# Dense mixtures in two woven stages, and routed mixtures in four woven streams

## The edit

It computes only the two chosen experts of each token. The groups lie in 4 sets of 4. Queries of all experts are still formed, written to memory, and the two chosen ones of each token gathered by indirect DMA; scores, softmax and context are made for these two. The context rows are scattered by indirect DMA into a region of memory for each expert, at a slot that a running count gives. When a set is complete, an expert stage takes tiles of 128 rows of one expert (at most 30 tiles a set), multiplies them by that expert's output matrix, which is loaded for each tile, and stores the rows; they are gathered back for each group, weighted and added. The feed-forward mixture goes the same way: scatter, at most 38 tiles a set with both matrices loaded for each, store, gather. The splitting into high and low parts is gone; all products are plain 32-bit.

The program of each engine is written as four streams of pieces (T tokens, A attention, M attention mixture, Z expert stage), put in one order that is the same for all engines and comes from a list of assumed lengths and lags; where several pieces are ready, A goes before M, before T, before Z. The loop is gone: all 16 groups are written out.

```diff
+SETS = [4, 4, 4, 4]
+def pairs_of(s, experts):
+    return -(-((2 * SETS[s] * GT + experts * (TILE - 1)) // TILE) // 2)
 ...
+def woven_order():
 ...
+        open_ = [(r, stream) for stream in "AMTZ" if at[stream] < len(pieces[stream])
+                 for r in [ready(stream)] if r is not None]
 ...
+        now = [stream for r, stream in open_ if r <= clock]
+        stream = now[0] if now else min(open_)[1]
 ...
+def weave(tokens, attention, mixture, experts):
+    streams = {"T": (None for g in range(G) for _ in tokens(g)),
+               "A": (None for g in range(G) for _ in attention(g)),
+               "M": (None for g in range(G) for _ in mixture(g)),
+               "Z": (None for s in range(NSET) for _ in experts(s))}
+    for name in ORDER:
+        next(streams[name])
 ...
 # TensorE: the feed-forward units of before
-                            for c in range(DC):
-                                mm(p_up[:, 0:GT], w1_hi[:, e, c, :], xn2_hi[:, c, :], start=(c == 0), stop=False)
-                                mm(p_up[:, 0:GT], w1_lo[:, e, c, :], xn2_hi[:, c, :], start=False, stop=False)
-                                last = mm(p_up[:, 0:GT], w1_hi[:, e, c, :], xn2_lo[:, c, :],
-                                          start=False, stop=(c == DC - 1))
 ...
 # TensorE: a feed-forward tile of after (three pieces for a pair of tiles)
+                        pe.wait_ge(x_tile_in[k].sem, 16 * (sum(len(range(k, 2 * f, 4)) for f in FPAIRS[:s]) + i // 4 + 1))
 ...
+                            last = turned(zb[i % 2][:, c * TILE:(c + 1) * TILE], x_tile[:, k, c * 128:(c + 1) * 128], ident[:, :])
 ...
+                        pe.wait_ge(w_tile_in[k].sem, 16 * (sum(len(range(k, 2 * f, 4)) for f in FPAIRS[:s]) + i // 4 + 1))
+                        for c in range(DC):
+                            last = mm(zb[i % 2][:, 2 * TILE:3 * TILE], w_tile[:, k, c * FH:(c + 1) * FH], xT_tile[:, i % 2, c, :],
+                                      start=(c == 0), stop=(c == DC - 1))
 ...
+                        mm(zb[i % 2][:, 0:D], hid[:, i % 2, :], w_tile[:, k, DC * FH:DC * FH + D],
+                           start=True, stop=True).then_inc(yf_ps.sem, 1)
 ...
 # TensorE: a context tile of after
+                        turned(zb[i % 2][:, 0:TILE], c_tile[:, k, :], ident[:, :]).then_inc(cT_ps.sem, 1)
 ...
+                        mm(zb[i % 2][:, TILE:TILE + D], cT_tile[:, i % 2, :], o_tile[:, k, 0:D],
+                           start=True, stop=True).then_inc(ya_ps.sem, 1)
 ...
 # GpSimd: the chosen queries of a group (6 transfers), its context rows to the experts (6)
+                pool.wait_ge(q_out.sem, q_out.at(g + 1, 0))
 ...
+                for t in range(NT):
+                    for k in range(2):
+                        P.indirect_dma_start(
+                            out=qg[:, t, k, :], out_offset=None, in_=q_dram[g % 2].ap(),
+                            in_offset=bass.IndirectOffsetOnAxis(ap=q_rows[:, 2 * t + k:2 * t + k + 1], axis=0)
+                        ).then_inc(qg_in.sem, 16)
 ...
+                pool.wait_ge(slota_dve.sem, g + 1)
+                pool.wait_ge(rows_act.sem, rows_act.at(g, 2))
+                for t in range(NT):
+                    for k in range(2):
+                        P.indirect_dma_start(
+                            out=c_dram[SET_OF[g]].ap(),
+                            out_offset=bass.IndirectOffsetOnAxis(ap=ra["rows"][:, 2 * t + k:2 * t + k + 1], axis=0),
+                            in_=ctx_rows[:, k, t, :], in_offset=None).then_inc(c_out.sem, 16)
 ...
 # GpSimd: the softmax subtraction of attention, in the same queue
+                    pool.wait_ge(s1_max.sem, s1_max.at(g, 2 * b + c + 1))
+                    P.tensor_tensor(s1[:, b % 2, c], s1[:, b % 2, c], s1max[:, b % 2, c].unsqueeze(2).broadcast_to((PT, NP, T)),
+                                    ALU.subtract).then_inc(s1_sub.sem, 1)
```

More of the change, by code:

```diff
@@ L49 @@
 BIG = 1e30
[L50 to L58, removed]
+QW = EA * HD
+HALF = QW // 2
+TILE = 128
+REGION = 2048
+SETS = [4, 4, 4, 4]
+FIRST = [sum(SETS[:s]) for s in range(len(SETS))]
@@ new lines, in z_pieces, with ready @@
+def z_pieces(s):
+    return ([(0, 12)] + [p for _ in range(APAIRS[s]) for p in ((0.3, 1.5), (0.9, 1.5))]
+            + [p for _ in range(SETS[s]) for p in ((0, 5), (0, 5), (0.7, 3), (1.2, 2), (0.6, 5))]
+            + [(0, 15)] + [p for _ in range(FPAIRS[s]) for p in ((0.5, 1.5), (0.9, 1.5), (0.9, 1))]
+            + [p for _ in range(SETS[s]) for p in ((0, 4), (0, 4))])
+def woven_order():
+    pieces = {"T": [(g, i, *p) for g in range(G) for i, p in enumerate(T_PIECES)],
+              "A": [(g, i, *p) for g in range(G) for i, p in enumerate(A_PIECES)],
+              "M": [(g, i, *p) for g in range(G) for i, p in enumerate(M_PIECES)],
+              "Z": [(s, i, *p) for s in range(NSET) for i, p in enumerate(z_pieces(s))]}
+    at = dict.fromkeys(pieces, 0)
+    ended = dict.fromkeys(pieces, 0.0)
+    when = {}
+    def ready(stream):
+        n, i, _, lag = pieces[stream][at[stream]]
+        start = ended[stream] + lag
+        need = []
+        if stream == "T" and i == 0 and n >= 1:
+            need = [("A", n - 1, 0, 0)]
+        elif stream == "T" and i >= 7 and n >= 1:
+            need = [("A", n - 1, 11, 1)]
+        elif stream == "A" and i == 0:
+            need = [("T", n, len(T_PIECES) - 1, 3)]
+        elif stream == "A" and i == len(A_PIECES) - 1 and n >= 1:
+            need = [("M", n - 1, 0, 0)]
+        elif stream == "M" and i == 0:
+            need = [("A", n, len(A_PIECES) - 1, 2)]
+        elif stream == "Z" and i == 0:
+            need = [("M", FIRST[n] + SETS[n] - 1, len(M_PIECES) - 1, 3)]
+        for other, m, j, wait in need:
+            if (other, m, j) not in when:
+                return None
+            start = max(start, when[other, m, j] + wait)
+        return start
+    clock, order = 0.0, []
+    while True:
+        open_ = [(r, stream) for stream in "AMTZ" if at[stream] < len(pieces[stream])
+                 for r in [ready(stream)] if r is not None]
+        if not open_:
+            break
+        now = [stream for r, stream in open_ if r <= clock]
+        stream = now[0] if now else min(open_)[1]
+        start = max(clock, ready(stream))
+        n, i, cost, _ = pieces[stream][at[stream]]
+        if cost:
+            clock = start + cost
+        ended[stream] = when[stream, n, i] = start + cost
+        at[stream] += 1
+        order.append(stream)
+    return "".join(order)
@@ L61 @@
+ORDER = woven_order()
 class Signal:
@@ L67, in at @@
     def at(self, g, n):
-        return g * self.per + n
+        return max(0, g * self.per + n)
+def weave(tokens, attention, mixture, experts):
[5 more added lines that the diff above has]
+        next(streams[name])
+    for name in streams:
+        assert next(streams[name], "end") == "end", name
 def build(nc, A, out):
@@ L144, in build @@
+        qg = sb("qg", [TT, NT, 2, HD])
+        qT = sb("qT", [128, 2, GT])
         krel = sb("krel", [128, NB, KW])
         v2 = sb("v2", [T, NB, HD])
[L146 to L155, removed]
@@ L168, in build @@
[L168 to L175, removed]
@@ L200, in build @@
[L200 to L212, removed]
+        p2 = sb("p2", [T, NB * 2, T])
@@ new lines, in build @@
+        ranka_ps = signal("ranka_ps")
+        ranka_dve = signal("ranka_dve")
+        slota_dve = signal("slota_dve")
+        qT_ps = signal("qT_ps", 2)
+        qT_act = signal("qT_act", 2)
+        sr_ps = signal("sr_ps", NB)
+        sr_act = signal("sr_act", 2)
+        sr_dve = signal("sr_dve", 2)
+        rel_out = [signal(f"rel_out{h}", 16) for h in range(2)]
+        rel_in = [signal(f"rel_in{h}", 16) for h in range(2)]
+        p2_sub = signal("p2_sub", 2)
+        p2_exp = signal("p2_exp", 2)
@@ new lines, in build @@
+        p2_dve = signal("p2_dve", 2)
+        p2T_ps = signal("p2T_ps", 2)
+        p2T_act = signal("p2T_act", 2)
+        ctx_ps = signal("ctx_ps", 2)
+        ctx_act = signal("ctx_act", 2)
+        rows_ps = signal("rows_ps", 2)
+        rows_act = signal("rows_act", 2)
+        c_out = signal("c_out", 16 * 2 * NT)
+        pada_dve = signal("pada_dve")
+        pada_out = signal("pada_out", 16 * (EA + 1))
+        plana_dve = signal("plana_dve")
+        backa_dve = signal("backa_dve")
+        c_in = [signal(f"c_in{i}", 16) for i in range(4)]
@@ new lines, in build @@
+        o_in = [signal(f"o_in{i}", 16) for i in range(4)]
+        cT_ps = signal("cT_ps")
+        cT_act = signal("cT_act")
+        ya_ps = signal("ya_ps")
+        ya_dve = signal("ya_dve")
+        ya_out = [signal(f"ya_out{i}", 16) for i in range(4)]
+        kept_in = signal("kept_in", 16)
+        goa_in = signal("goa_in", 16 * 2 * NT)
+        x2_dve = signal("x2_dve")
+        z_var = signal("z_var")
+        z_pow = signal("z_pow")
+        x2n_dve = signal("x2n_dve")
+        xn2T_ps = signal("xn2T_ps", DC)
@@ new lines, in build @@
```

(200 more changed lines are left out.)

2083 lines of the change are left out of this document (1115 added, 968 removed).

## The program it belongs to

```python
h = silu(patches @ W1 + b1) @ W2 + b2                  # 768 -> 256 -> 256
h = concatenate([h, txt], axis=1)                      # 81 tokens
h = h + attn(layernorm(h))                             # 16 heads of 16, ALiBi, causal
h = h + ffn(layernorm(h))

def ffn(src):
    xn = layer_norm(src, ln1_w, ln1_b)
    x = src + moa(xn)
    return x + moe(layer_norm(x, ln2_w, ln2_b))

def moa(x):                                            # 8 experts, 2 of them per token, HD = 128
    gates = topk_gates(x @ gate_w, 2)                  # softmax over the 2 best logits, 0 elsewhere
    q = (einsum('bsd,edh->bseh', x, q_w) + q_b) * HD ** -0.5
    k, v = x @ k_w + k_b, x @ v_w + v_b                # shared by the experts
    scores = einsum('bqeh,bkh->beqk', q, k) + relative(q, rel_table)
    ctx = einsum('beqk,bkh->bqeh', softmax(scores), v)
    return einsum('bqeh,ehd,bqe->bqd', ctx, o_w, gates) + gates @ o_b

def moe(x):                                            # 16 experts, 2 of them per token, FH = 128
    gates = topk_gates(x @ ff_gate_w, 2)
    h = relu(einsum('bsd,edh->bseh', x, w1) + b1)
    return einsum('bseh,ehd,bse->bsd', h, w2, gates) + gates @ b2
```

## Baseline

| what | value |
|---|---|
| time, median of 3 runs | 2213.46 us (2210.15 to 2222.11) |
| profiled execution: its time / its span | 2225.74 us / 2223.9 us |
| TensorE: busy, instructions | 2115.5 us (95%), 13376 |
| sum over its groups of matmuls by line | about 2,747 us |
| the six groups of expert products, L494, L495, L496, L505, L507, L508 | 195.2 + 166.2 + 166.4 + 189.2 + 163.9 + 164.2 = 1,045 us |
| gate broadcast L489; output bias L719 | 82.6 us; 32.5 us |
| VectorE, ScalarE, GpSimd: busy | 1136.8 us (51%), 945.6 us (43%), 579.8 us (26%) |
| mean granted TensorE clock | 0.944 |
| chain that ended last | TensorE 68%, issue 15%, VectorE 8%, GpSimd 4%, DMA 2% |
| DMA moved | 69.24 MB, mean 31 GB/s |

### One profiled run, no edit

One profiled execution on the slowest core, in us unless ns is written; L12 is line 12 of the kernel. 1 busy time (PEld: TensorE's weight loads), 2 busy tenths in 40 slices (PEclk: granted clock), 3 DMA queues, 4 the chain that ended last, 5 costly groups with the idle time before them and its releaser, 6 DMA issues.

```text
span 2223.9 us, 37959 instructions
## 1 busy us (share of the span) xinstructions
PE 2115.5 (95%) x13376; PEld 1769.0 (80%) x13376; DVE 1136.8 (51%) x2993; ACT 945.6 (43%) x2225; POOL 579.8 (26%) x598
## 2 busy tenths in 40 slices
PE   6889999999999999999999999999999999999988
PEld 5769788787877878788787877878788787887866
DVE  3355554644546355553644656355553654546453
ACT  2234534434444344534444444444534445344433
POOL 2022231421323223231331323123231322313222
PEclk8788999989999899999999999899999999999998
DMA  3220201002020020200102020020200102010010
GB/s 124 80 52 1 57 10 43 24 1 60 7 57 10 1 60 7 57 10 22 45 1 59 8 57 10 1 60 7 57 10 16 51 1 57 10 42 11 1 49 10
DMA packets 115368, 69.24 MB, mean 31 GB/s; under 512 B 66269, under 2 KB 110438, under 8 KB 114834
## 3 DMA queue, kind: packets, MB, share of 16 engines
q1 hardware_dynamic: 113298, 61.58, 10.5%
q10 hardware_dynamic: 1920, 5.31, 0.7%
HBM read 34.69 MB, written 32.18 MB: 30 GB/s over the span
## 4 chain that ended last, share of the span: by engine, by line
PE 68%; issue 15%; DVE 8%; POOL 4%; DMA 2%; ACT 1%; SPq 1%; DVEq 0%; POOLq 0%; ACTq 0%
PE pa L718 6%; PE pa L551 6%; PE pa L574 5%; PE pa L643 5%; PE pa L659 5%; PE p_up L494 4%; PE pa L563 3%; PE pa L457 3%; PE p_acc L505 2%; PE p_up L496 2%; PE p_up L495 2%; PE p_acc L508 2%; PE p_acc L507 2%; PE pa L605 2%; PE pa L469 2%
## 5 line engine op out<-in xcount | busy, mean ns | idle before, releaser
L830 ACT ACTIVATE hid_hi<-gated 128x324 fp32r<-128x324 f32 x256 | 121.0, 473 | 438.4 <-PE p_acc L508 380.2
L1033 POOL TENSOR_TENSOR w_lo<-ff_w,w_hi 128x256 fp32r<-128x256 f32 x256 | 194.3, 761 | 375.8 <-ACT w_hi L835 375.6
L1215 DVE SCALAR_TENSOR_TENSOR gated<-p_up,ff_b,gate 128x324 f32<-128x324 f32 x256 | 141.3, 552 | 226.0 <-PE p_up L496 222.7
L1047 POOL TENSOR_TENSOR scores_room<-scores_room,s2max 108x486 f32<-108x486 f32 x128 | 128.0, 1000 | 307.7 <-DVE s2max L1272 307.7
L494 PE MATMUL p_up<-xn_hi,w_hi 128*128 128x324 f32 x512 | 195.2, 381 | 8.9 <-DVE gated L1215 8.8
L551 PE MATMUL pa<-qeT,sr 128*108 128x81 f32 x1536 | 180.4, 277 | 17.1 <-issue 14.5
L551 PEld LDWEIGHTS pa<-qeT,sr 128*108 128x108 f32 x1536 | 171.0, 192 | 25.7 <-issue 22.5
L505 PE MATMUL p_acc<-hid_hi,w_hi 128*128 128x324 f32 x512 | 189.2, 370 | 2.3 <-POOL w_lo L1033 0.5
L1068 POOL TENSOR_TENSOR sr<-sr,scores_room 108x486 f32<-108x486 f32 x48 | 63.9, 1331 | 448.6 <-DMA scores_room<-rel_scratch 448.6
L718 PE MATMUL pa<-moa_ow,ctxT 128*108 128x256 f32 x768 | 175.2, 381 | 0.5 <-ACT ctxT L936 0.5
L496 PE MATMUL p_up<-xn_lo,w_hi 128*128 128x324 f32 x512 | 166.4, 325 | 0.0
(11 more groups left out here) (171 smaller groups left out, 4301.0 us busy)
## 6 DMA issues: line engine op xcount, KB each, us to landing
rel_scratch<-sr SPq DMA_DIRECT2D x64, 407.5 KB
xT<-x_in SPq DMA_DIRECT2D x16, 588.0 KB, 3.8
scores_room<-rel_scratch SPq DMA_DIRECT2D x128, 51.3 KB
out<-src ACTq DMA_DIRECT2D x16, 324.0 KB
scores_room<-rel_scratch SPq DMA_DIRECT2D x128, 34.2 KB
scores_room<-rel_scratch SPq DMA_DIRECT2D x128, 17.1 KB
hT<-txt_in SPq DMA_DIRECT2D x32, 64.0 KB, 2.0
gated<-ff_w_in SPq DMA_DIRECT2D x16, 128.0 KB, 2.2
```

The lines of the kernel that those rows point to most:

```text
L1033: nc.gpsimd.tensor_tensor(w2_lo[:, e % 2, :], ff_w2[:, e, :], w2_hi[:, e % 2, :].bitcast(F32), ALU.subtract).then_inc(w2lo_pool.sem, 1)
```

## Forecast, written ahead of the run

The prediction took the tensor engine to bound the kernel: 1,480 us for the woven part plus 300 us for the lone last set gave 1,780 us, range 1,560 to 2,060 us with 8 chances in 10.

## Timing with the edit

The kernel now needs 27.2% more time.

The changed kernel takes 2818.95 us (2817.19 to 2826.15) against 2216.41 us in the same runs: a ratio of 1.2725 (1.2681 to 1.277), slower by 27%. The profiled execution took 2818.1 us, its span is 2816.3 us.

A forecast was written before the change was run, and what follows sets the result against it.

The forecast's parts named there:

- 1,480 us woven: Part where experts run among the other streams: 1,260 us of tensor work at a busy share of 0.85, so 1,480 us.
- 300 us alone: Last set's experts, with nothing to hide under: 34 tile pairs and eight gather-and-gate chains, 300 us together.
- The tensor engine bounds the kernel: Whole kernel before: TensorE busy 146 of 150 us at clock 0.95, so work removed counts if it stays fed.
- 0.77 of their times by line: TensorE lines overlap, sum 2,747 us against 2,115 busy; so net -1,020 us by lines is taken as -785 busy.
- 1,330: Tensor work left in the changed kernel after the net saving of 785 us busy: about 1,330 us.
- 34 tile pairs at 3 to 5 us: Tiles of the lone last set's expert stage, one part of its 300 us.
- eight gather-and-gate chains of 15 to 25 us: Gathering and gating in the lone last set's expert stage, the other part of its 300 us.
- A woven set: Expert sets before the last: counted inside the woven part's 1,480 us, with no separate cost given for a set.
- The other side: GpSimd's queue: 584 indirect transfers at 3 us make 2,030 us, delay softmax subtractions, end near 2,330 us; slower had chance 0.10.
- the 860 us reckoned at that price: GpSimd's load with each indirect transfer at 1.0 us, including the 278 that stay: about 860 us.
- 120 and 152: Added TensorE tiles: 120 context tiles at 1.1 us, 136 us, and 152 feed-forward tiles at 2.5 us, 376 us, by lines.

## Afterwards

### Why the prediction was wrong

It forecast 1,780 us, faster; the kernel takes 2,819 us against 2,216 us. The main cause: the routed experts add far more time than leaving out dense ones won in the kernel before. With all expert stages put behind everything else, the streams of tokens, attention and mixture ended at 1,503 us and each of the four expert stages took 400 us; so of the changed kernel's 2,816 us the experts add 1,313 us. In the kernel before, leaving out 13 of the 16 dense feed-forward experts on all engines won only 42 us of 2,221. (The expert stages also hold the output products of the attention mixture, which that run left dense; these had 208 us by lines before, and what they were worth in time was not tried.) In the two terms of the prediction's sum, 1,480 us woven and 300 us alone became 1,755 and 1,061 us: the step that failed by most is that only the last set's experts would run alone.

- **The tensor engine bounds the kernel, so what the change takes off it counts.** For the dense feed-forward this step failed. TensorE was busy 95% of the time before, yet taking out two thirds of the feed-forward matmuls left the time at 2,232 us (2,220 in the same runs for the kernel before), and nearly emptying them gave 2,269 us (2,222). Two things gave it back: the granted clock fell from 0.94 to 0.82 and 0.80, and the matmuls that were not touched took longer (in the same 1,830 us they kept TensorE busy for 1,448 instead of 1,247 us with the products nearly emptied); and waits that the feed-forward had filled came open (TensorE idle for 214 instead of 54 us with 13 experts gone). The Trainium skill, "Trainium Kernel Development and Optimization", section Performance Expectations, calls matmul busy time a bad metric for how close a kernel is to roofline, because matmuls are pipelined. The runs agree: 95% busy went with almost no time to win from fewer feed-forward matmuls. Of the clock the Trainium skill says, in "TensorE: Matmul & The Clock Gate", Part 1, that "the default state is throttled, and activity releases the throttle"; the rows agree at both ends, 0.96 with the dense products and 0.50 in a stretch of 158 us with TensorE busy for 16.

- **The dense matmuls were worth 0.77 of their times by line.** Mis-sized as well. In the kernel before, where the granted clock is 1.00 (1,000.5 to 1,002.5 us), they start 0.15 us apart although each record is 0.31 us long (TensorE in order of time: start us, us):

```profile
1001.17 0.31 PE L496 MATMUL p_up<-xn_lo,w_hi 128*128 128x324 f32 x1
1001.32 0.31 PE L494 MATMUL p_up<-xn_hi,w_hi 128*128 128x324 f32 x1
1001.47 0.31 PE L495 MATMUL p_up<-xn_hi,w_lo 128*128 128x324 f32 x1
```

  One factor for all lines took too much off for these: the lines of their two banks add to 1,117 us and kept TensorE busy for 333 + 352 us (0.61), those of bank `pa`, with nearly all other work, to 1,522 us for 1,479 (0.97). Tensor busy time after is 1,638 us, not 1,330, and at a mean clock of 0.73, not 0.94.

- **The woven part takes 1,480 us, and only the last set's experts have nothing to hide under: 300 us.** The number 1,480 came out near a measured one by luck and for other work: tokens, attention and mixture alone take 1,503 us. The experts were not hidden in it. They come last in the order, so set 0 is stretched over ten groups, and only 1.33 of the four sets stand ahead of the end of the mixture; after it, 1,061 us run with nothing beside them. The prediction gave no count of the order for this. With the experts first in the order instead, the kernel took 2,604 us, 215 us less: the order is a part of the loss of 603 us, and not the largest.

- **What a lone stage costs was reckoned at 300 us; it is 400.** Both of its terms are above their ranges: 34 tile pairs at 3 to 5 us were 32 pairs in 192 us, 6.0 each; eight gather-and-gate chains of 15 to 25 us took 208 us, 26 each. It is a chain through memory: gather, normalise, gate, scatter, tiles with two loads each, store, gather. Of 400 us TensorE works 125. With the six gathers of the next group moved ahead of this group's six scatters a group's turn fell from 33.1 to 18.8 us and the kernel took 2,702 us, so that part is a matter of the chain and not of how much is moved; for the tiles no run separates the two. The Trainium skill gives, in "DMA: Bandwidth & Descriptors", section Anatomy of one DMA, a fixed cost of about 2 us for a transfer issued through GpSimd, most of it completion. The gathers of the expert stage took 2.8 us here from the start of the issuing instruction to landing, somewhat more; the transfers of zeros took 2.2 to 2.4.

- **A woven set was taken as nearly free.** By differences it costs 184 us (with 1.33 sets in the weave instead of none, 287 us were won, 216 a set of 400) to 236 us (with 1.31 more, 215 us won, 164 a set). A single woven set of four groups so costs more than 13 dense feed-forward experts did in all 16 groups of the kernel before.

- **The other side, GpSimd at 3 us for each of 584 indirect transfers, 2,330 us.** Not what happened: they take 1.0 us each, 1.3 us from start to start, and GpSimd's 843 us lie beside the 860 us reckoned at that price. They hurt as links of the chain: 98 of them a set, at 1.3 us about 127 us of its 400 (an estimate).

- **Small slips that decide nothing.** The tiles are 112 and 144, not 120 and 152, and a transpose and two records of the rows named make 1.04 us and not 1.1, so 125 us for 120 tiles and not 136; together about 40 us by lines.

What stays open: the three streams' 1,503 us against 2,216 us before hold a mixture that is routed and products woven in another way; how the 713 us divide among these was not tried, so it is not shown either that the rest of the tensor work that was taken off won nothing. Nor was dense feed-forward tried beside the new weave, where it may find fewer waits to fill than the 42 us tell; at starts 0.15 us apart its 3,072 matmuls are 460 us of TensorE (an estimate, for the high clock), against the 1,313 us that the experts add.

### What to carry to other kernels

A busy share of 95% does not price an engine's work: take out a part of the suspected work, read the granted clock and the waits that open, and only then count what a change may win. Routing to experts trades columns, which may be cheap where they fill waits, for a chain through memory; price the chain as it runs alone, link by link, and count in the written order how much of it really has something beside it. Where every engine follows one fixed order, "goes last" means late, not hidden, and a waiting piece stops the others.

### What the runs showed of the hardware that was not expected

Work that was not touched slowed down when other work left: with the feed-forward products nearly emptied, a context product of the attention mixture (128 rows by 324 columns) went from 466 to 782 ns a record, with TensorE still busy for 92% of the stretch (1,687 of 1,830 us) and the mean granted clock of the stretch at 0.81 of full speed, a mean of its two levels of 1.2 and 2.4 GHz. With 13 of the 16 experts left out it was 787 ns. A high busy share alone did not keep the clock up here. The line of this product (count | busy us, mean ns), in the kernel before and with the products nearly emptied:

```profile
L679 PE MATMUL pa<-p1T,v 81*128 81x324 f32 x256 | 87.5, 466 | 0.3 <-ACT p1T L931 0.3
```

```profile
L676 PE MATMUL pa<-p1T,v 81*128 81x324 f32 x256 | 160.5, 782 | 0.3 <-ACT p1T L928 0.3
```

An indirect transfer cost GpSimd the same 1.0 us whether it gathered 108 rows of queries, scattered tokens or wrote 128 rows of zeros (964 to 1,012 ns by line).
